# A fused convolution, window attention and graph network kernel: the sort's blocks copied back by ScalarE, and index work and scatters moved

### What does this kernel compute?

```python
x = relu(sum_over_32_paths(relu(bn(relu(bn(conv3x3(relu(bn(x @ w1))))) @ w3)) ) + x)
t = tokens(x)
t = t + window_attention(layernorm(t))                  # 8 heads of 8
h = (layernorm(t)[:16384] @ W_gat).reshape(M, 4, 4)     # M = 16384 nodes
e = leaky_relu(a_src[src] + a_dst[dst])                 # one value a head and edge
alpha = segment_softmax(e, dst)
agg = segment_sum(h[src] * alpha, dst)
w = softmax_of_top2(layernorm(agg).mean_over_heads)
t = t + sum_over_4_experts(w * (gelu(x @ W1) @ W2 + b2))
```

### What was edited?

The copies back from the transposes go from VectorE to ScalarE, placed in ScalarE's program in the order in which TensorE makes the blocks; each sort step takes one slot and a tile has ten. The widening of the sixth image goes behind GpSimd's memsets, into the attention. The one-hot compares are spread over the first eight strips, the count is at strip 9, and the six place steps are at strips 36 to 56. In the table part of stage one the squares go to ScalarE and the scaling to VectorE, and GpSimd does 72 of the 128 scatters there. AHEAD is 5.

```diff
-AHEAD = 4
+AHEAD = 5
 EARLY = 6
 EARLY_STRIPS = 74
+EARLY_SCATTERS = 72
...
-SORT_SLOTS = (5, 5, 6, 7, 8, 9, 10, 11, 12, 13, 14)
+SORT_SLOTS = (5, 6, 7, 8, 9, 10, 11, 12, 13, 14)
...
-            dve.wait_ge(self.turn_ready, turns * self.ROUNDS + r + 1)
+            act.wait_ge(self.turn_ready, turns * self.ROUNDS + r + 1)
             size = LOW // self.ROUNDS
-            dve.tensor_copy(self.buffers[1 - now][:].rearrange("h (p l) -> h l p", l=LOW)[:, r * size:(r + 1) * size, :],
-                            bank[:].rearrange("h (l p) -> h l p", p=128)).then_inc(self.turn_done, 1)
+            act.activation(self.buffers[1 - now][:].rearrange("h (p l) -> h l p", l=LOW)[:, r * size:(r + 1) * size, :],
+                           bank[:].rearrange("h (l p) -> h l p", p=128), ACT.Copy).then_inc(self.turn_done, 1)
...
-            slot += 1 if mark is None else 2
+            slot += 1
...
-                for n in range(N):
+                for n in range(N - 1):
...
+            def copies_back(n, t, lo, hi):
+                for k, at in enumerate(SORT_SLOTS):
+                    if lo <= at - 1 < hi and tile_of(n, t) * len(SORT_SLOTS) + k in turn_back:
+                        turn_back.pop(tile_of(n, t) * len(SORT_SLOTS) + k)()
...
                         relu(*ahead(n, t, -1), first)
+                    copies_back(n, t, FOLD_AT, TURN_AT + 1)
                     if not (first and t <= 1):
                         turned(*ahead(n, t, -2))
                     if not (last and t + 2 >= TILES):
                         stack_parts(*ahead(n, t, 2))
                     if not (first and t == 0):
                         squares(*ahead(n, t, -1))
+                    copies_back(n, t, TURN_AT + 1, TAPS_AT[-1])
                     if not (last and t + 3 >= TILES):
                         h2_relu(*ahead(n, t, 3))
+                    copies_back(n, t, TAPS_AT[-1], CHUNKS)
...
-                sort_at.update((slot, steps[SORT_FIRST + k]) for slot, k in sort_slots.items())
+                sort_at.update((slot, steps[SORT_FIRST + k]) for slot, k in sort_slots.items() if marks[k] is None)
...
+                if index is not None and i == index.SHIFT_AT:
+                    index.store_shift(sp)
+                if index is not None and i == index.PLACE_AT[-1] + 8:
+                    index.store_places(sp)
...
                 pool.memset(q_exp[1][:], 0.0).then_inc(zeroed, 1)
+                for kx in range(WIN):
+                    late(pool, kx)
                 index.gather_keys(pool)
...
+                if index is not None and i < 2 * index.COLS // HOT:
+                    index.hots(dve, i)
                 if index is not None and i == index.COUNT_AT:
                     index.totalled(dve)
                     index.grouped_at(dve)
+                if index is not None and i in index.PLACE_AT:
+                    index.place_step(dve, index.PLACE_AT.index(i))
...
-    COUNT_AT = 2
+    COUNT_AT = 9
...
+    def hots(self, dve, i):
+        g, d = divmod(i, 2)
+        dve.tensor_tensor(self.hot[d][:, g * HOT:(g + 1) * HOT, :], self.iota[:].unsqueeze(1).to_broadcast([128, HOT, 128]),
+                          self.digit[:, d, g * HOT:(g + 1) * HOT].unsqueeze(2).to_broadcast([128, HOT, 128]), ALU.is_equal)\
+           .then_inc(self.hot_ready, 1)
...
-    STEP_AT = (0, 1, 2, 3, 4, 5, 6, 7, 8, 9, 10, 13)
+
+    STEP_AT = (0, 1, 2, 3, 4, 5)
+    PLACE_AT = (36, 38, 40, 42, 44, 56)
+    SHIFT_AT = 50
...
+    def place_step(self, dve, i):
+        done, keep = self.link, self.keep
+        keyf = self.keys[:].bitcast(F32)
+        upto, pos, none = self.upto, self.pos, self.none
+        if i == 0:
+            dve.wait_ge(self.keys_in, 16 * 128)
...
+    def scatter(self, pool, b_dram, placed, lo, hi):
+        keep = self.keep
+        for t in range(lo, hi):
+            pool.indirect_dma_start(out=b_dram, out_offset=bass.IndirectOffsetOnAxis(ap=keep.posi[:, 1, t:t + 1], axis=0),
+                                    in_=keep.node_dst[:, t, :], in_offset=None,
+                                    bounds_check=EDGES - 1, oob_is_err=False).then_inc(placed, 16)
...
-                if 2 <= i and not first:
+                if 2 <= i:
...
-        if first:
+        if index is not None:
             @block.gpsimd
             def _(pool):
-                for i in range(COUNT + 2):
-                    if i < COUNT:
-                        squares(pool, i)
-                    if 2 <= i:
-                        scale(pool, i - 2)
+                pool.wait_ge(index.placed, 1)
+                for k, (a, b) in enumerate(cuts):
+                    if a < EARLY_SCATTERS:
+                        pool.wait_ge(row_done, k + 1)
+                        index.scatter(pool, b_dram, b_placed, a, min(b, EARLY_SCATTERS))
...
-                if i < COUNT and not first:
+                if i < COUNT:
...
-        for t in range(128):
+        for t in range(EARLY_SCATTERS, 128):
...
+    def widen(n, widened):
+        rows = vpad[n]
+        return lambda eng, kx: eng.dma_start(
+            vwin[n, :, kx], bass.AP(rows.tensor, rows.offset + kx * C, [[PW * C, PH], [QCOLS * C, BLOCKS], [1, C]])).then_inc(widened[n], 16)
```

More of the change, by code:

```diff
@@ L216, in __init__, with steps_of @@
         self.steps = sum(step[0] != "turn" for step in self.plan)
-    def vector_steps(self, dve, bank):
+    def steps_of(self, dve, act, bank):
         now, steps, turns = 0, 0, 0
@@ L353, in conv_part @@
             sort = Sort(sort_key, sort_other, signs, stepped, turn_ready, turn_done)
-            marks = [mark for _, mark in sort.vector_steps(None, None)][SORT_FIRST:]
+            marks = [mark for _, mark in sort.steps_of(None, None, None)][SORT_FIRST:]
             sort_slots = sort.schedule(marks)
@@ L734, in qkv @@
                 act.activation(v[:, g % 3], psV[0:TOK, 0:SUB * C].rearrange("p (s c) -> p s c", c=C), ACT.Copy).then_inc(v_done, 1)
+            turn_back = {}
+            if prologue:
+                steps = [step for step, _ in sort.steps_of(None, act, psTurn)]
+                turn_back.update((slot, steps[SORT_FIRST + k]) for slot, k in sort_slots.items() if marks[k] is not None)
+            def copies_back(n, t, lo, hi):
+                for k, at in enumerate(SORT_SLOTS):
+                    if lo <= at - 1 < hi and tile_of(n, t) * len(SORT_SLOTS) + k in turn_back:
+                        turn_back.pop(tile_of(n, t) * len(SORT_SLOTS) + k)()
             def image(n, first, last):
@@ L862, in _ @@
                 dve.wait_ge(built, 2)
-                steps = [step for step, _ in sort.vector_steps(dve, psTurn)]
+                steps = [step for step, mark in sort.steps_of(dve, None, psTurn)]
                 for step in steps[:SORT_FIRST]:
                     step()
-                sort_at.update((slot, steps[SORT_FIRST + k]) for slot, k in sort_slots.items())
+                sort_at.update((slot, steps[SORT_FIRST + k]) for slot, k in sort_slots.items() if marks[k] is None)
             def rest(n, t):
@@ L913, in _, with attention_part @@
                 sort_at[at]()
-def attention_part(nc, block, lasting, io, lo, hi, t1_dram, q_dram, kpad_dram, vwin_dram, t2_dram, widened, index=None, begin=None, over=None, late=None):
+def attention_part(nc, block, lasting, io, lo, hi, t1_dram, q_dram, kpad_dram, vwin_dram, t2_dram, widened, late, index=None, begin=None, over=None):
     with ExitStack() as ctx:
@@ L924, in attention_part @@
         COUNT = hi - lo
-        image0 = EARLY if late is not None else 0
+        image0 = EARLY if index is None else 0
         HALF = BLOCKS // 2
@@ L1026, in _ @@
             for i in range(COUNT + 6):
-                if late is not None and 2 <= i < 2 + WIN:
+                if index is None and 2 <= i < 2 + WIN:
                     late(sp, i - 2)
+                if index is not None and i == index.SHIFT_AT:
+                    index.store_shift(sp)
+                if index is not None and i == index.PLACE_AT[-1] + 8:
+                    index.store_places(sp)
                 if i < COUNT:
@@ L1253, in __init__ @@
         self.key_in = sem("i_key_in"); self.done_sem = sem("i_done"); self.hot_ready = sem("i_hot_ready"); self.counted = sem("i_counted")
-        self.totals = sem("i_totals"); self.based = sem("i_based"); self.grouped = sem("i_grouped"); self.iota_set = sem("i_iota_set")
+        self.totals = sem("i_totals"); self.based = sem("i_based"); self.grouped = sem("i_grouped");
         self.firsts = sem("i_firsts"); self.limits = sem("i_limits"); self.stored = sem("i_stored"); self.edge_stored = sem("i_edge_stored")
@@ L1260, in place @@
     def place(self, bank):
-        self.psI, self.psC, self.psB = bank[:, 128:256], bank[:, 256:384], bank[:, 384:385]
+        self.psC, self.psB = bank[:, 128:256], bank[:, 384:385]
     def load(self, sp):
@@ L1272, in digits @@
         dve.wait_ge(self.key_in, 64)
```

(36 more changed lines are left out.)

1 line of the change is left out of this document (removed).

### What did one profiled run look like?

One profiled execution on the slowest core, in us unless ns is written; L12 is line 12 of the kernel. 1 busy time (PEld: TensorE's weight loads), 2 busy tenths in 40 slices (PEclk: granted clock), 3 DMA queues, 4 the chain that ended last, 5 costly groups with the idle time before them and its releaser, 6 DMA issues. The chain is left out here.

```text
span 5113.6 us, 46024 instructions
## 1 busy us (share of the span) xinstructions
PE 2557.7 (50%) x13822; PEld 1737.0 (34%) x13822; DVE 2428.5 (47%) x3757; ACT 1511.7 (30%) x5754; POOL 2685.4 (53%) x2539
## 2 busy tenths in 40 slices
PE   5877788753999965884992422022201221022032
PEld 2444444433888852444882200000000000000022
DVE  6988778772899853543785111011110111011187
ACT  1333333322888821443781211011101111011000
POOL 1011121121730036777777777777777777777464
PEclk8777778755999956866895666566656665566565
DMA  4687887763444343653443211011111111111144
GB/s 91 107 128 126 111 115 114 105 84 60 106 111 103 91 118 55 103 92 76 109 95 92 61 45 45 8 45 45 45 13 40 45 45 38 13 43 43 39 162 151
DMA packets 561627, 398.74 MB, mean 78 GB/s; under 512 B 371620, under 2 KB 485452, under 8 KB 558180
## 3 DMA queue, kind: packets, MB, share of 16 engines
q1 hardware_dynamic: 357656, 241.70, 19.1%
q10 hardware_dynamic: 97931, 114.22, 12.1%
q0 software_dynamic: 105792, 39.88, 8.4%
HBM read 249.97 MB, written 160.83 MB: 80 GB/s over the span
## 5 line engine op out<-in xcount | busy, mean ns | idle before, releaser
L1678 POOL DMA_INDIRECT e_row<-scratch_table,k_edge x2048 | 2026.4, 989 | 678.1 <-issue 678.1
L1832 PE MATMUL f_psY<-f_hid,f_w 128*128 128x512 f32 x392 | 209.7, 685 | 1451.7 <-ACT f_hid L1793 1451.7
L1721 DVE TENSOR_TENSOR e_e<-e_row,e_b 128x512 f32<-128x512 f32 x16 | 11.2, 701 | 1748.5 <-DMA e_row<-scratch_table,k_edge 1748.4
L405 POOL DMA_DIRECT2D scratch_vwin<-scratch_vpad x60 | 168.0, 2804 | 1010.0 <-DMA scratch_vpad<-v_c 577.4
L1832 PEld LDWEIGHTS f_psY<-f_hid,f_w 128*128 128x128 f32 x392 | 81.5, 219 | 1577.2 <-issue 1568.8
L1135 ACT ACTIVATE prob_a<-psS_a,low_a 128x100 f32<-128x100 f32 x1568 | 512.5, 371 | 62.2 <-DVE low_a L1174 58.1
L543 PE MATMUL psH_c<-h_c,c_w 128*128 128x448 f32 x1008 | 524.6, 613 | 8.6 <-ACT h_c L666 4.9
L1060 PE MATMUL psS_a<-keys_a,q_exp_a 84*128 84x100 f32 x3136 | 417.2, 287 | 173.9 <-DMA keys_a<-in_kfeat 162.2
L1747 ACT ACTIVATE e_weight<-e_drop 128x1024 f32<-128x1024 f32 x16 | 16.9, 1056 | 1644.2 <-DVE e_drop L1730 1644.2
L565 PE MATMUL psE_c<-stack_c,c_w 75*128 75x448 bf16 x896 | 356.5, 444 | 237.5 <-DVE acc_c L897 211.0
L897 DVE SCALAR_TENSOR_TENSOR acc_c<-psE_c,acc_c 128x896 f32<-128x896 f32 x392 | 426.2, 1087 | 81.2 <-PE psE_c L565 77.6
(11 more groups left out here) (291 smaller groups left out, 4811.7 us busy)
## 6 DMA issues: line engine op xcount, KB each, us to landing
stack_c<-scratch_parts_c ACTq DMA_DIRECT2D x504, 112.0 KB
val_a<-scratch_vwin SPq DMA_DIRECT2D x112, 350.0 KB
e_row<-scratch_table,k_edge POOLq DMA_INDIRECT x2048
scratch_y<-f_y ACTq DMA_DIRECT2D x49, 512.0 KB, 2.8
scratch_state<-e_state SPq DMA_DIRECT2D x16, 1536.0 KB, 6.3
g_y<-scratch_y SPq DMA_DIRECT2D x24, 1024.0 KB, 7.6
scratch_parts_c<-h2p_c ACTq DMA_DIRECT2D x56, 336.0 KB, 7.7
keys_a<-scratch_kpad SPq DMA_DIRECT2D x112, 155.0 KB
```

What stands on the lines that cost most here:

```text
L405: eng.dma_start(vwin_dram[image0 + n, :, kx], bass.AP(rows.tensor, rows.offset + kx * C, [[PW * C, PH], [QCOLS * C, BLOCKS], [1, C]])).the ...
L1678: pool.indirect_dma_start(out=self.row[s][:, f, :], out_offset=None, in_=table_dram[0:NODES], in_offset=bass.IndirectOffsetOnAxis(ap=keep. ...
L1832: m = pe.matmul(psY[par][:, e // 2, :], w2[:, e, :], hid[e][:], start=e % 2 == 0, stop=e % 2 == 1)
```

### What were the times without the change?

| | us |
| --- | --- |
| median of three runs (lowest, highest) | 5132.74 (5124.02, 5147.74) |
| the profiled execution's own time | 5115.46 |
| its span | 5113.6 |

### Faster or slower?

Run time stayed within half a per cent, down by 0.44%.

The changed kernel takes 5112.94 us (median of 15 runs, 5104.14 to 5123.12) against 5133.29 us for the kernel before, run beside it (15 runs, 5116.92 to 5156.48): a ratio of 0.9956, 95% interval 0.9943 to 0.9969. It is faster by 20 us, where 192 us were forecast. The profiled execution after, 5123.12 us with a span of 5121.3, is the longest of its runs; that of before, 5115.46 us with a span of 5113.6, is shorter than all 15 of its own. So the two traces differ by +7.7 us while the medians differ by -20 us. Stages are compared with that in mind.

What follows compares the result with a forecast made beforehand. Stage two was taken as bound by GpSimd, the gap by TensorE waiting for GpSimd's memset, the convolution by VectorE. 5132.7 - 97 + 6 - 73 - 40 + 12 = 4941 us, eight times in ten between 4885 and 4995.

Steps and rivals of the forecast that it cites:

- Freeing VectorE of 56 copies in the convolution: Convolution: VectorE is the limit; its copies and idle time before them take 84.5 us, half counted, 40 us saved.
- The strongest way to the other side: Convolution copies on ScalarE stall 168 us, scatters lengthen the table part 97 us: about 5228 us; slower by over 0.5%: 0.02.
- Index work in the attention: Attention: compares and place steps enter a stage with all three engines about nine tenths busy, 12 us more.
- The table part "about even": Table part of about 125 us: stays about even in length.
- The 6 us charged for the scatters' late end: Table part: scatters start some 30 us in and need 97 us, so 6 us are charged.
- 72 scatters moved out of stage two: Stage two, bound by GpSimd: 72 fewer scatters at 1.34 us each ahead of the gathers, 97 us less.
- The memsets ahead of the widening: Gap between convolution and attention: first scores move from 1222.68 to about 1149 us, 73 us less.

### Why was the prediction wrong?

The forecast was 4941 us, 192 us faster; the kernel took 5113 us and was 20 us faster. The direction and both large gains were right. Three stages, forecast as a gain of 40 us, a loss of 12 us and about even, gave back 157 us. The main cause, with 103 of these, is that work which was moved to ScalarE for its price there came to stand in ScalarE's program behind other work, while TensorE waited for it (72.5 us in the convolution) or for what follows from it (30.6 us in the table part). The other 53.5 us were lost in the attention, most of them to a fallen clock of TensorE beside long steps of VectorE.

- **Freeing VectorE of 56 copies in the convolution: forecast 40 us saved, measured 72.5 us lost.** This is the step that failed most. The price of the copies was right (1.03 us each on either engine), and that compares would wait behind ScalarE's squares was seen. What was missed is that nine DMA issues stand ahead of these squares in each tile. They mostly take 3.5 us, but over 5 us in 11 of the 42 tiles; in one they held ScalarE for 12.38 us while TensorE waited 13.36 us for the copy behind them. And the premise that TensorE gains where VectorE is relieved didn't hold: its wait for VectorE's accumulation fell from 171.8 to 163.6 us only, while 82.5 us of waits for ScalarE's copies came in place of some 33 us of waits for VectorE's. With the copies alone back on VectorE the convolution ended at 1144.9 us instead of 1193.6 and the kernel was 62 us faster than before, not 20. With the copies left on ScalarE and only the DMA issues moved behind them it ended at 1145.9 us, the waits for the copies fell from 82.5 to 18.3 us, and the kernel was 45 us faster than before. Four traces with the changed kernel's convolution end it at 1189.3 to 1207.6 us, so both ends are well outside their spread. The rest, 14 to 24 us, goes with the denser slots; it is no larger than the spread of single traces and isn't shown. The trace of before had the sign: ahead of its squares ScalarE stood idle for 260.5 us with "issue" as the cause, in the same view that gave the price of the copies:

```profile
L704 ACT ACTIVATE sq_c<-t_c,stat_c 112x64 f32<-112x64 f32 x164 | 55.0, 336 | 274.6 <-issue 260.5 <-DVE stat_c L841 14.1
```

- **The strongest way to the other side, a stall of 3 us in each of the 56 copying rounds and scatters that lengthen the table part: called without support in the rows, and half true.** It named the stall in the right place, at 168 us; what was measured is 82.5 us in 24 waits, up to 19.4 us each. The scatters didn't slow the table part: with the squares first it took 117.2 us beside them, 124.6 us before without them.
- **Index work in the attention: forecast 12 us lost, measured 53.5 us.** The step added VectorE's microseconds to a stage in which three engines are nine tenths busy, and left TensorE's clock out. Beside four place steps of 2.3 to 4.4 us the granted clock stood at 0.73 to 0.84 for 100 us. The same work in pieces of 0.68 us left it at 1.00 and gave 27 us back (601.5 us instead of 628.1), although it took VectorE 3 us more. Over the whole attention TensorE's busy time rose from 538.9 to 573.9 us for the same matmuls, 35 of the 53.5 us. With the compares and the later count in the first strips the clock was below 1.00 until 1375 us, and with both back in their old place until 1325 us; that gave 23 us (604.7 us). Other traces with neither mended took 625.1 to 634.0 us. With both mended, and the sort and the table part mended too, the attention took 585.2 us, 10.5 us over the 574.7 of before. Only the place steps and the widening are extra work in it then, so this is near the forecast 12 but no test of it, as the 12 were to pay for the compares too.
- **The table part "about even": measured 30.6 us longer.** The forecast gave no reason for it and didn't say where ScalarE's squares would stand. They stood behind copies that wait for TensorE, and a step took 8.92 us. With the squares at the head of the loop a step took 5.38 us, the part 117.2 us, and the kernel was 39 us faster than before, not 20. The 6 us charged for the scatters' late end were 12.6 us once the part was that quick.
- **72 scatters moved out of stage two: forecast 97 us, measured 80 us in the changed kernel's trace and 83 to 98 us in six others that leave 56 there.** Right. The longest idle time ahead of a gather is 13.1 us, so a full ring of buffers held none for long; what four buffers would have done wasn't run.
- **The memsets ahead of the widening: forecast 73 us, measured 68 us.** TensorE's gap fell from 101.6 to 33.3 us, and it was 33.0 us with the compares ahead of the attention too, so they weren't what ended it. Right.
- **The sum.** 40 + 72.5 in the convolution, 41.5 in the attention, 24.6 in the table part, 17 in the gathers and 5 in the gap are 200 us, which is what parts the forecast of -192 us from the +8 us of the two traces. Against the changed kernel, and by the medians beside the kernel before, the copies back on VectorE are worth 42 us, the pieces 21, the compares 20 and the squares 18, 101 us in all. Together, with the old slots of the sort too, they gave 121 us: the kernel took 4990 us, 142 us less than before.

### What carries over to other kernels?

Before work is moved to an engine because it has time, read that engine's program at the place where the work goes: what stands ahead of it, and for whom does each of these wait? A DMA issue counts there although the profile's page doesn't count it as busy; look at the idle time put down to "issue", and at the longest of the issues, not only at their mean. In a stage where TensorE is nearly full, put extra work of other engines in many small pieces: in this kernel the same work cost 27 us more in four steps of 2.3 to 4.4 us than in 24 of 0.68 us. And take the sum of a change that acts in many places apart by stage: two gains of 149 us together and three losses of 157 us look like a change that does nothing.

### What did the runs show of the hardware?

- Nine DMAs of 112 KB issued from ScalarE's program mostly held it for 3.3 to 3.5 us, 0.35 us each. In 11 of 42 tiles they held it for over 5 us, in one for 12.38 us and in one for 19.2 us. The Trainium skill, "Perfetto Trace Analysis", section 'What "DMA-bound" means', says that this window on the issuing engine is the making of descriptors and not the moving of data. The trace agrees in so far as ScalarE could go on at 708.79 us, right after the last issue of the nine from 696.30 us, and it shows that the window holds up the engine's arithmetic too.
- A transposed block of 128x512 f32 is copied from PSUM in 1.03 us on ScalarE and 1.05 us on VectorE.
- Beside VectorE steps of 2.3 to 4.4 us the granted clock was 0.73 to 0.84 with TensorE busy for 20.8 to 22.5 us of each 25 us; beside pieces of 0.68 us it was 1.00 with TensorE busy for 22.1 to 23.0 us. The busy share hardly tells the two; the number of matmuls does, 160 to 198 against 229 to 244.
